# A new order of work in three attentions of one fused kernel

**Trace summary.** How to read it: one execution, slowest core, us unless ns; L and a number is a source line. 1 busy time by engine, 2 the same in 40 slices (tenths; PEclk the granted TensorE clock), 3 DMA queues, 4 the chain that set the end, 5 groups by cost and what they waited for, 6 DMA issues and landing times. The chain is left out here.

```text
span 3942.5 us, 83848 instructions
## 1 busy us (share of the span) xinstructions
PE 3205.9 (81%) x23722; PEld 2538.7 (64%) x23722; DVE 2361.1 (60%) x6625; ACT 1844.6 (47%) x5234; POOL 1474.4 (37%) x2210
## 2 busy tenths in 40 slices
PE   6999999999997383999999637578888848659877
PEld 5888888888886372777777526245555535528746
DVE  5666666666666145666666515457777734576554
ACT  3556565656554031555555313256666633333223
POOL 2222222222221572444444276044444413336333
PEclk9999999999998596999999758789899978879978
DMA  8200000000000132000000132000111111100013
GB/s 140 39 1 5 4 1 5 4 1 5 0 5 11 61 94 60 3 3 3 5 3 7 38 94 85 0 27 27 33 30 33 33 47 51 47 0 12 12 31 87
DMA packets 161529, 112.76 MB, mean 29 GB/s; under 512 B 25648, under 2 KB 149824, under 8 KB 161152
## 3 DMA queue, kind: packets, MB, share of 16 engines
q1 hardware_dynamic: 147456, 83.56, 9.3%
q0 software_dynamic: 13184, 27.19, 2.0%
q10 hardware_dynamic: 768, 0.53, 0.1%
HBM read 45.86 MB, written 43.87 MB: 23 GB/s over the span
## 5 line engine op out<-in xcount | busy, mean ns | idle before, releaser
L351 POOL TENSOR_TENSOR aa_prob<-aa_prob,aa_inv 128x128 f32<-128x128 f32 (+1 forms) x512 | 249.2, 508 | 917.1 <-DVE aa_inv L567 917.1
L663 POOL TENSOR_TENSOR ab_prob<-ab_prob,ab_inv 128x128 f32<-128x128 f32 (+1 forms) x512 | 248.9, 508 | 334.5 <-DVE ab_inv L819 327.9
L374 PE MATMUL aa_proj<-aa_xs,aa_w 128*128 128x256 f32 x1280 | 362.3, 398 | 12.4 <-DMA aa_w<-in_L_attn_a_W_qkv 11.0
L787 ACT ACTIVATE ab_prob<-ab_ps_score,ab_low 128x128 f32<-128x128 f32 (+1 forms) x512 | 211.7, 424 | 304.0 <-PE ab_ps_turn L721 301.9
L482 ACT ACTIVATE aa_qkv<-aa_proj 128x512 f32<-128x512 f32 x384 | 229.4, 597 | 256.9 <-PE aa_proj L374 196.3
L1792 POOL TENSOR_TENSOR lm_sq<-lm_comp 128x512 f32<-128x512 f32 x128 | 161.3, 1260 | 274.1 <-DVE lm_comp L1958 261.6
L270 PE MATMUL n_turned<-ident,XN 128*128 128x128 f32 x256 | 56.1, 373 | 234.2 <-DVE XN L252 234.0
L374 PEld LDWEIGHTS aa_proj<-aa_xs,aa_w 128*128 128x128 f32 x1280 | 213.8, 191 | 44.7 <-issue 12.5
L493 ACT ACTIVATE aa_th_su<-aa_look_su 128x384 f32<-128x384 f32 x256 | 125.7, 491 | 242.8 <-PE aa_look_su L418 242.8
L540 DVE SCALAR_TENSOR_TENSOR aa_look<-aa_th_look,aa_ahead 128x384 f32<-128x384 f32 x256 | 183.2, 716 | 88.4 <-ACT aa_th_look L488 88.4
L813 DVE TENSOR_REDUCE ab_low<-ab_ps_score 128x1 f32<-128x128 f32 (+1 forms) x512 | 147.2, 350 | 140.3 <-PE ab_ps_score L714 140.3
(11 more groups left out here) (524 smaller groups left out, 9115.0 us busy)
## 6 DMA issues: line engine op xcount, KB each, us to landing
rt_pairs<-rt_empty SPq DMA_DIRECT2D x2, 4615.0 KB, 42.6
lm_feat<-la_qk SPq DMA_DIRECT2D x64, 128.0 KB
rt_slots<-rt_empty SPq DMA_DIRECT2D x2, 2515.5 KB, 45.3
fa_xin<-rt_back SPq DMA_DIRECT2D x8, 512.0 KB, 7.3
fb_xin<-rt_back SPq DMA_DIRECT2D x8, 512.0 KB, 7.3
lm_staged<-la_stack SPq DMA_DIRECT2D x32, 128.0 KB, 2.2
lm_feat<-la_qk SPq DMA_DIRECT2D x256, 8.0 KB
XN<-rt_back SPq DMA_DIRECT2D x8, 512.0 KB, 5.8
```

The source lines that it names most:

```text
L351: ins = nc.gpsimd.tensor_tensor(prob[:, h, a:b], prob[:, h, a:b], inv[:, h, t:t + 1].broadcast_to([P, b - a]), ALU.mult)
L374: ins = nc.tensor.matmul(proj[:, i * SEQ:(i + 1) * SEQ], w[:, m, :], xs[:, k, :], start=True, stop=True)
L663: ins = nc.gpsimd.tensor_tensor(prob[:, h, a:b], prob[:, h, a:b], inv[:, h, t:t + 1].broadcast_to([P, b - a]), ALU.mult)
L787: nc.scalar.activation(prob[:, h, a:b], ps_score[:, h, a:b], ACT.Exp, bias=low[:, h, t:t + 1], accum_out=total[:, h, t:t + 1]).then_inc(ex ...
```

**Starting point.**

| what | value |
|---|---|
| time, median of three runs | 3952.53 us |
| profiled execution, its time / span | 3944.2 us / 3942.5 us |
| PE busy, share of the span | 3205.9 us, 81% |
| VectorE (DVE) busy | 2361.1 us, 60% |
| ScalarE (ACT) busy | 1844.6 us, 47% |
| GpSimd (POOL) busy | 1474.4 us, 37% |
| look product (L540), all: min / median / max | 541 / 558 / 981 ns |
| one copy of the heads in the first attention (L505) | 0.37 us |
| its stretch 40 to 1236 us: PE busy, granted clock | 1174.90 us, 1.00 |
| TensorE's idle before L708 (scores, second attention) | 35.5 us |
| TensorE's idle before L1868 (helical, third attention) | 80.6 us |

**Task.**

```python
# first attention: six projections a head; future = key after query
term1 = where(future, 0, (qc*s) @ vu.T)
look  = where(future, sigmoid((qu*s) @ ku.T), 0)
Su    = term1 @ look.T
scores = (qc*s) @ kc.T - silu(Su)
out   = softmax(where(future, -max, scores)) @ vc @ W_out
# second attention: keys and values from a latent
kv  = (x @ w_kv_down) @ w_kv_up
out = softmax(causal((x @ w_q) @ k.T * s)) @ v @ w_out
# third attention: dot product mixed with a "helical" product of unit vectors
qn, kn = l2norm(q_hel), l2norm(k_hel)      # q_hel = q @ Whel + bhel, in pairs
out = softmax(0.5 * dot + 0.5 * helical(qn, kn)) @ v @ Wo
```

**Change tried.** In the first attention, the bar on the two diagonal blocks is added by one matmul of 256 columns over a strided output instead of two of 128, and ScalarE copies the heads after the two tanh of the look instead of before them. In the second, TensorE does the two turnings of step n-2 before the first projection of step n. In the third, ScalarE copies the output and the first turned block before the inverse root, and VectorE takes the first two maxima before the clamp.

```diff
 # first attention, TensorE, lookup_sum
-                    nc.tensor.matmul(su[:, P:SEQ], T[:, P:SEQ], L[:, 0:P], start=False, stop=False)
-                    nc.tensor.matmul(su[:, SEQ:TRI], sh.ident16[:], bar16[:], start=False, stop=True)
-                    nc.tensor.matmul(su[:, 0:P], T[:, 0:P], L[:, 0:P], start=True, stop=False)
-                    nc.tensor.matmul(su[:, 0:P], sh.ident16[:], bar16[:], start=False, stop=True).then_inc(su_mm, 1)
+                    nc.tensor.matmul(su[:, P:SEQ], T[:, P:SEQ], L[:, 0:P], start=False, stop=True)
+                    nc.tensor.matmul(su[:, 0:P], T[:, 0:P], L[:, 0:P], start=False, stop=True, skip_group_check=True)
+                    corners = su[:, 0:TRI].rearrange("p (b c) -> p b c", c=P)[:, 0:3:2, :]
+                    nc.tensor.matmul(corners, sh.ident16[:], bar16[:].unsqueeze(1).broadcast_to([P, 2, P]), start=False,
+                                     stop=True, skip_group_check=True).then_inc(su_mm, 1)
 # first attention, ScalarE, body
-                    if y:
-                        heads(n - 3)
                     if a:
                         tanh_look(n - 1, 0)
                         tanh_look(n - 1, 1)
+                    if y:
+                        heads(n - 3)
                     if q:
                         keep(n, k, 0)
 # second attention, TensorE, body
                     if a:
                         score(n - 1, 1 - k)
-                    if q:
-                        project(n, k, 0)
                     if o:
                         turn(n - 2, 0)
                         turn(n - 2, 1)
+                    if q:
+                        project(n, k, 0)
                     if y:
                         output(n - 3)
 # third attention, ScalarE, body
-                        if live(r, TURNS):
-                            inverse_root(r, (k - 1) % 2)
                         if live(w, TURNS):
                             keep_out(w, (k - 5) % KINDS)
                         if live(o, TURNS):
                             keep_turned(o, 0)
+                        if live(r, TURNS):
+                            inverse_root(r, (k - 1) % 2)
 # third attention, VectorE, body
-                        if live(r, TURNS):
-                            clamp(r, (k - 1) % 2)
                         if live(a, TURNS):
                             maximum(a, 0)
                             maximum(a, 1)
+                        if live(r, TURNS):
+                            clamp(r, (k - 1) % 2)
```

**Estimate beforehand.** Each of three attention loops was taken as bound by its own ring of waits. First attention's gain 22, second's loss 9 and third's gain 10 sum to 23 us faster: 3929 us, range 3890 to 3948.

**Outcome.** The kernel now needs 1.6% less time.

The changed kernel took 3885.07 us (median of four runs, 3882.91 to 3888.33) beside 3949.16 us for the kernel before in the same session: a ratio of 0.984, 95% interval 0.9827 to 0.9853, so about 64 us faster. The profiled execution has a span of 3881.9 us against 3942.5, a difference of 60.6 us.

A forecast was written before the change was run, and what follows sets the result against it.

The forecast's parts named there:

- the merged bars: First attention: one weight load and one small matmul fewer per head's sum, 15 to 28 us gained, 22 taken.
- would only wait longer: First attention: the look product, asking 0.26 us earlier, still waits beside GpSimd's normalising, so no gain is counted.
- the late heads copy: First attention: copying the heads later starts the tanh 0.26 us earlier, counted as 0 us.
- side case: First attention: the look product slips in between GpSimd's two products, up to 0.30 x 128 = 38 us more gained.
- The mechanism: Second attention: the idle 0.51 us ahead of the scores goes, but the second turning needs GpSimd's product; 9 us lost.
- The step of 4.80 us: Second attention: length of each of its 128 steps in the kernel before, as the prediction read it.
- the ring: Second attention: heads copies, reciprocal, GpSimd, turn, project, output, attend add to 4.87 us a step, +0.07 x 128 = 9 us.
- a ring (scores, attend, turn, copy, roots, exps, scores): Third attention: this chain of waits still adds to 8.77 us a turn, 0.16 x 64 = 10 us gained.
- The base: Third attention: the kernel before takes 64 turns of about 8.95 us, from which the gain is counted.

**Why the prediction fell short.**

**The main cause.** The change made the kernel about 64 us faster, where 23 us were forecast. The first attention alone became 60.6 us shorter; the gain of 22.6 us in the third and the loss of 17.7 in the second nearly cancel. Two thirds of the 60.6 us come from the heads copy: moved behind the two tanh on ScalarE, with nothing else changed, it made the kernel 36.6 us faster. It does so because VectorE's first look product then asks while GpSimd runs the first, narrow one of its two normalising products, goes between the two, and takes 0.59 us where it took 0.89, while GpSimd's second product takes 0.93 us instead of 0.61; TensorE's wait of 0.30 us a step for the term masked behind it is gone, 0.30 x 128 = 38 us. The other third is the merged bars, 21.1 us. That the heads copy works through the order against GpSimd, and not through the earlier tanh as such, was shown by leaving the tanh where it was and doing GpSimd's wide product first: 40.0 us faster, with the look at 0.56 us and GpSimd's pair stretched from 0.97 to 1.31 us.

**The step that failed.** The prediction saw VectorE's look product collide with GpSimd's normalising, and wrote that the look, asking 0.26 us earlier, "would only wait longer". So it put the late heads copy at 0 in its sum, where that copy alone measured 36.6 us; that the look might slip in between GpSimd's two products stood beside it as a side case worth up to 38 us. It was the side case that came true. What was missed is that GpSimd's pair was not held as one: the look that asked while the first product ran went ahead of the second. Half of the evidence was in the kernel before. In its first steps the look product came first, and it was GpSimd's pair that took longer, 1.37 us, so each engine waited for the instruction that was running; this is its timeline:

```profile
56.64 0.56 DVE L540 SCALAR_TENSOR_TENSOR aa_look<-aa_th_look,aa_ahead 128x384 f32<-128x384 f32 x1 [0.21 <-ACT aa_th_look L488]
56.66 1.37 POOL L351 TENSOR_TENSOR aa_prob<-aa_prob,aa_inv 128x128 f32<-128x128 f32 x2
...
57.59 0.86 DVE L540 SCALAR_TENSOR_TENSOR aa_look<-aa_th_look,aa_ahead 128x384 f32<-128x384 f32 x1
```

The other half was a sum: the narrow product takes 0.40 us, and with the tanh 0.26 us earlier the look would ask 0.50 - 0.26 = 0.24 us after GpSimd's start (measured: 0.22), so while the narrow product still ran. That it then goes ahead of the wide one, no row of the kernel before showed.

The Trainium skill, on its page "SBUF — State Buffer", section "SBUF: two separate sides", says that a VectorE instruction with two inputs in SBUF and a GpSimd instruction that reads SBUF exclude each other, and that the one that starts first holds the ports they share for the whole instruction. The traces agree: 0.89 us for the look that came second, 0.56 for the one that came first. The Trainium skill, same page, section "Who interferes with whom", also says that a VectorE instruction with at most one SBUF input, outside VectorE's two-port modes, does not contend with GpSimd. The traces agree: the masked term, which has one of its inputs in PSUM, where TensorE left it, took 0.55 us at 599.35 beside GpSimd's product in the changed kernel, as long as without it. That it is ports that the two share, no run here shows.

**The merged bars.** Forecast at 22 us (0.06 to 0.11 us a head), and right: alone, the merge shortened the first attention by 21.1 us and the kernel by 14.7 us.

**The second attention.** The mechanism was right: the second turning waits for GpSimd's normalising, in a ring with the heads copy and the reciprocal. The size was off, a loss of 9 us forecast and 17.7 measured. The step of 4.80 us before was read rightly, 117 of the 127 steps have it; the term that was too small is the ring, summed to 4.87 us, where most steps after the change take 4.95 to 5.04. Two of its places came out longer than in the step read before: the first projection follows the second turning after 0.48 us (1723.53 to 1724.01), where half of the 0.76 us for two turnings had been 0.38, and the output matmuls hold 0.55 us instead of 0.45. With the second turning put back behind the projection and the first left ahead of it, the kernel went to 3818.64 us, 66 us below the changed one.

**The third attention.** The gain forecast was 10 us, the difference of a ring (scores, attend, turn, copy, roots, exps, scores) of 8.77 us and turns of about 8.95; the two differ by 0.18 us and not by the 0.16 of the sum, which would be 11 us. The gain was 22.6 us. The base was near: the median turn before is 8.92 us. The ring is 8.66 us: from the exps' start to the next copy's start ScalarE takes 2.85 us, where most turns before had 3.03. That makes 0.26 us a turn, about 15 us in 60 turns, of which about 1 us is lost again in the three turns that fill the pipeline. Another 9 us were in no term of the sum: the 60 turns before, with 14 uneven ones, are together 9.0 us longer than 60 of the median (5 to 8 us in the three other runs that left this phase as it was), and after the change no uneven turn is left. The 15 us are the new order's and not the clock's, for turns at a granted clock of 1.00 are 8.88 to 8.99 us apart in the old order (3053 to 3151 us) and 8.66 in the new. The traces tie the 9 us to TensorE's clock: in the slowest turns the helical matmuls took 1.95 us at 1.2 GHz right behind a wait of 1.71 us, and after the change, with no such wait, the granted clock is 1.00 over most of the phase. That the wait brings the clock down is not shown: where GpSimd's wide product went first and the third attention was as before, waits of 1.22 to 1.31 us a turn stood beside a granted clock of 1.00 from 2710 to 2820 us. How the third attention's two changes, on ScalarE and on VectorE, share the gain was not tried.

**The sum.** Missed were 38 us in the first attention and 13 in the third, against 9 too little loss in the second.

**What to carry to other kernels.**

Where two engines hold each other up, as VectorE and GpSimd did here, look at the single instructions: which one is running when the other engine asks, and what stands behind it. Reordering the long and the short one on the engine that nobody waits for can be worth as much as shortening the path, here 40.0 us for swapping two products on GpSimd.

Before moving a consumer ahead, ask when each of its inputs is there; of two turnings one was ready and one was not, and moving only the ready one made a loss of 17.7 us a gain of 49.0. And look at all steps of a phase, not at one: the third attention's typical turn held 15 us of gain, and its 14 uneven turns held another 9.

**What the runs showed of the hardware.**

A VectorE product with two SBUF inputs went between two back-to-back GpSimd products when it asked during the first: it then took 0.56 to 0.59 us (0.54 us alone) and GpSimd's pair 1.28 to 1.31 us in place of 0.97. Only the second of the pair got longer, the wide one from 0.61 to 0.93 us or, in the other order, the narrow one from 0.40 to 0.74.

TensorE's granted clock was 0.66 from 2770 to 2780 us, in the third attention of the kernel before, behind 1.71 us of idle time; the matmuls there ran at 1.2 GHz, eight helical ones in 1.95 us instead of 1.13. After the change the waits there are 0.88 and 0.32 us, and the granted clock between 2600 and 2900 us is 1.00.
